# Maximum layer: every tenth group of edges picked by TensorE with one-hot columns

## The chip, the cores and the metric

The kernel runs on one NeuronCore of one Trainium2 chip. The time is the device time of one execution in microseconds; the median of three timed runs is 3849.8 us (3845.86 to 3851.27). One more execution was profiled, and all rows below come from it.

## The reference

The graph has 6250 nodes with 128 features and 206250 edges, sorted by destination. Two graph convolutions (sum over the incoming edges) are followed by a layer that takes the maximum over them:

```python
# layers 1 and 2
msg = h[src_a] * norm[:, None]
out = jax.ops.segment_sum(msg, dst_a, num_segments=n)
...
x = _layernorm(x + _L0_gnn_ref(x, edge_index, ...))
# layer 3, the maximum layer
msg = x[src] * edge_weight[:, None]
pooled = jax.nn.relu(msg @ pool_w.T + pool_b)
aggregate = jax.ops.segment_max(pooled, dst, num_segments=x.shape[0])
aggregate = jnp.maximum(aggregate, 0.0)
h = jnp.concatenate([x, aggregate], axis=-1)
out = jax.nn.relu(h @ final_w.T + final_b)
x = _layernorm(x + out)
```

The kernel multiplies the nodes by `pool_w` before the edges are touched, so the maximum layer's edge work is: fetch the row of a table for each edge, multiply it by the edge's weight, and take a running maximum that starts anew at each destination.

## The kernel before

The program is one stream per engine; the engines meet only through semaphores that are written out by hand. A loop over `k` runs the three layers (k = 0, 1: sums; k = 2: maximum). Each layer has an edge stage and then a node stage.

Edge stage of the maximum layer, `general()` with k = 2. The edges stand in 404 groups of 512 (GC = 4 chunks of P = 128 edges; the last group is padding only). For each group:
- VectorE copies the group's 4 x 128 table indices into a window `idx_win` (L1286) as soon as the gather of four groups before has landed;
- GpSimd issues four indirect DMAs of 128 rows each into one of four buffers `got` (L622);
- ScalarE multiplies the four 128 x 128 pieces by the edge weights, in place (L740);
- TensorE transposes them into `bank_a` in PSUM, so that features are the partitions and edges the columns (L928);
- VectorE runs the scan over the 512 columns, max(previous + mask, value) (L1293); `mask`, loaded by SyncE, is 0 inside a destination and a very low number where one starts; the start value is the last column of the group before;
- TensorE transposes the result back into `bank_b` (L915), ScalarE copies it to `rows` (L731), SyncE stores it to `scan_rows` (L539), 256 KB a group.

The order on each engine is fixed by the code: on TensorE the transposes of group g, then the way back of group g - 1; on ScalarE the scaling of g, then the copy of g - 1.

The edge stages of layers 1 and 2 take another way, `short()`. Part of the edges is gathered (16 chunks per turn), the others (36 chunks per turn) go through TensorE: counts of edges between table tile and cell are built with one-hot compares on VectorE (L1252, L1254: the compared row `iota` lies in PSUM as bf16) and then multiplied by the table, which is split into three bf16 parts (high, middle, low) so that their sum has the precision of f32 (L837 in layer 1, L862 in layer 2, 216 columns wide). Small matmuls of 6 columns (L850) do the gathered chunks.

A node stage works in seven turns of seven tiles of 128 nodes (TG = 7): GpSimd gathers the last row of each node's edges (L612), VectorE combines (L1315), TensorE transposes (L945) and multiplies (L950), VectorE adds and normalises (L1382, L1387, L1398, L1401, L1403, L1412; ScalarE gives the square root, L775). With k = 1 TensorE transposes the normalised nodes (L960) and makes from them the table of the maximum layer (L965; ScalarE copies it to `tab`, L783) and the half of the last product that needs no edges (L968; copied to `own`, L785). In the node stage of layer 1 (k = 0) the three bf16 parts of layer 2's table are made too: casts on ScalarE (L768, L759), subtractions on VectorE (L1335, L1341). At the start of the maximum layer VectorE writes the first four windows (L1120) and then adds a bias to `own` (L1277).

The preparation (0 to some 120 us of the span) turns the edge lists by TensorE (L805, `flips`), and VectorE derives from them the cell and low parts of the indices (L1023 to L1032).

## Time and profile before

| | |
|---|---|
| median of the timed runs | 3849.8 us |
| profiled execution | 3847.98 us |
| its span, first to last instruction | 3846.1 us |
| mean granted clock of TensorE | 0.698 of 2.4 GHz |
| busy: TensorE, VectorE, ScalarE, GpSimd | 2245.9, 1507.9, 1364.0, 2674.3 us |

Busy tenths in 40 slices of 96 us show the stages: layers 1 and 2 up to slice 18, then the maximum layer.

```profile
PE   3399999995699999763343334333433433343333
DVE  5688888884200000072222222222222222222226
ACT  4466666662100000033333333333333333333330
POOL 4566666664577777657777777777777777777765
PEclk9999999997799999885555555555555555555555
```

PE is TensorE, PEld its weight loads, DVE VectorE, ACT ScalarE, POOL GpSimd, SP SyncE. A digit of 9 is 90% or more busy. PEclk is the granted clock in tenths, so 5 is 1.2 GHz. In a row of a timeline the bracket gives the idle time before the instruction and whose work ended it; in a row of a group the numbers are busy us, mean ns of one, idle us before them.

### The profile page before, as it was taken

How to read it: one execution, taken by the hardware profiler on the slowest of the kernel's cores; microseconds unless marked ns; L12 is line 12 of the kernel's file. 1: busy time of each engine (PE TensorE's matmuls, PEld its weight loads, DVE VectorE, ACT ScalarE, POOL GpSimd, SP SyncE). 2: the span in 40 equal slices, each digit the busy share in tenths (PEclk: the TensorE clock that was granted, in tenths of full speed). 3: DMA queues.
4: the chain of work that ended last, by engine and by line, in shares of the span. 5: the costliest groups of instructions: out<-in, count | busy, mean ns of one | idle time of the engine just before them, and what ended most of it. 6: DMA issues, size and time to landing. Idle time of an engine off the chain costs nothing. (4 is left out here: it accounts for less than half of the span.)

```text
span 3846.1 us, 62837 instructions
## 1 busy us (share of the span) xinstructions
PE 2245.9 (58%) x16402; PEld 1951.4 (51%) x16402; DVE 1507.9 (39%) x4280; ACT 1364.0 (35%) x3541; POOL 2674.3 (70%) x2825
## 2 busy tenths in 40 slices
PE   3399999995699999763343334333433433343333
PEld 1288888884689989753333333333333333333333
DVE  5688888884200000072222222222222222222226
ACT  4466666662100000033333333333333333333330
POOL 4566666664577777657777777777777777777765
PEclk9999999997799999885555555555555555555555
DMA  7354555554355555524455555555545544555552
GB/s 204 108 171 169 171 178 176 174 169 143 114 205 199 205 185 206 176 70 124 131 131 131 132 131 132 130 131 133 131 130 133 130 131 130 133 131 131 130 124 73
DMA packets 290813, 561.20 MB, mean 146 GB/s; under 512 B 67733, under 2 KB 180754, under 8 KB 282754
## 3 DMA queue, kind: packets, MB, share of 16 engines
q1 hardware_dynamic: 198610, 366.36, 29.7%
q0 software_dynamic: 92080, 193.58, 20.2%
q14 instruction: 92, 0.75, 0.1%
q8 instruction: 31, 0.51, 0.1%
HBM read 345.33 MB, written 214.36 MB: 146 GB/s over the span
## 5 line engine op out<-in xcount | busy, mean ns | idle before, releaser
L622 POOL DMA_INDIRECT got<-table,idx_win x1616 | 1526.7, 945 | 527.0 <-issue 489.9
L622 POOL DMA_INDIRECT got<-table,idx_turn x992 | 945.0, 953 | 461.8 <-issue 312.6
L928 PE MATMUL bank_a<-ident,got 128*128 128x128 f32 x1616 | 450.2, 434 | 1235.1 <-ACT got L740 1231.7
L928 PEld LDWEIGHTS bank_a<-ident,got 128*128 128x128 f32 x1616 | 289.0, 217 | 1396.0 <-ACT got L740 1045.5
L1293 DVE TENSOR_TENSOR_SCAN scan<-mask,scan,bank_a 128x512 f32<-128x512 bf16 x403 | 515.9, 1280 | 914.5 <-PE bank_a L928 914.5
L740 ACT ACTIVATE got<-got,wgt_t 128x128 f32<-128x128 f32 x1616 | 515.7, 389 | 424.2 <-DMA got<-table,idx_win 424.2
L731 ACT COPY rows<-bank_b 128x512 f32<-128x512 f32 x404 | 236.7, 586 | 853.8 <-PE bank_b L915 853.8
L915 PE MATMUL bank_b<-ident,scan 128*128 128x128 f32 x1616 | 428.7, 421 | 0.5 <-DVE scan L1293 0.5
L1254 DVE TENSOR_SCALAR region<-bank_d,cell_t 128x294 bf16<-128x294 bf16 x1116 | 404.9, 363 | 3.9 <-issue 2.3
L884 PE MATMUL bank_c<-region 128*128 128x294 bf16 x1116 | 326.6, 293 | 55.8 <-DVE region L1254 52.5
L915 PEld LDWEIGHTS bank_b<-ident,scan 128*128 128x128 f32 x1616 | 351.4, 230 | 0.9 <-DVE scan L1293 0.9
L1252 DVE TENSOR_SCALAR region<-bank_d,low_t 128x128 bf16<-128x128 bf16 x1116 | 311.4, 279 | 72.5 <-PE bank_c L884 59.7
L837 PE MATMUL bank_a<-region 128*128 128x216 bf16 x2352 | 294.2, 256 | 0.0
L715 ACT CAST region<-bank_c 128x294 bf16<-128x294 f32 x576 | 232.7, 407 | 168.6 <-PE bank_c L884 159.5
L850 PE MATMUL bank_d<-region,got 128*128 128x6 f32 x1984 | 251.5, 251 | 52.3 <-issue 46.2
L837 PE MATMUL bank_a<-xin,region 128*128 128x216 bf16 x2205 | 279.7, 256 | 0.0
L850 PEld LDWEIGHTS bank_d<-region,got 128*128 128x128 f32 x1984 | 250.1, 198 | 57.9 <-issue 50.8
L1286 DVE COPY idx_win<-src_t 128x4 uint32 (+1 forms) x400 | 69.3, 173 | 518.4 <-DMA got<-table,idx_win 518.4
L715 ACT CAST xin<-bank_c 128x294 bf16<-128x294 f32 x540 | 218.9, 407 | 115.7 <-PE bank_c L884 108.6
L862 PE MATMUL bank_a<-region 128*128 128x216 bf16 x2352 | 239.5, 260 | 14.1 <-DVE region L1341 14.1
L701 ACT COPY rows<-bank_b 128x256 f32<-128x256 f32 x62 | 23.2, 375 | 626.5 <-PE bank_b L876 576.2
L1213 DVE TENSOR_TENSOR_SCAN scan<-region,scan,bank_d 128x96 f32<-128x96 bf16 x60 | 24.9, 414 | 550.6 <-PE bank_d L850 548.9
(169 smaller groups left out, 2323.5 us busy)
## 6 DMA issues: line engine op xcount, KB each, us to landing
scan_rows<-rows SPq DMA_DIRECT2D x404, 256.0 KB
mask<-max_mask SPq DMA_DIRECT2D x404, 128.0 KB, 3.8
kept_counts<-region SPq DMA_DIRECT2D x16, 2646.0 KB
region<-kept_counts SPq DMA_DIRECT2D x16, 2646.0 KB
kept_counts<-xin SPq DMA_DIRECT2D x15, 2646.0 KB
xin<-kept_counts SPq DMA_DIRECT2D x15, 2646.0 KB
got<-table,idx_win POOLq DMA_INDIRECT x1616
got<-table,idx_turn POOLq DMA_INDIRECT x992
```

The source lines that it names most:

```text
L622: nc.gpsimd.indirect_dma_start(got[:, s, c, :], None, table[k][:, :], bass.IndirectOffsetOnAxis(ap=window[:, c:c + 1], axis=0))\
L715: nc.scalar.copy(counts[h][:, :, j * WIN:(j + 1) * WIN], build[j % 2].rearrange("p (a l) -> p a l", l=WIN)).then_inc(kept[k], 1)
L740: a = nc.scalar.activation(got[:, s, c, :], got[:, s, c, :], ACT.Copy, scale=wgt_t[:, bass.ds(g * GC + c, 1)])
L837: mm = nc.tensor.matmul(bank_a[:, h, 0:DC], parts[:, q, a, :], counts[h][:, a, :], start=(a == 0 and q == 0), stop=(a == TILES - 1 and q = ...
L850: mm = nc.tensor.matmul(bank_d[:, 1, c * WIN:(c + 1) * WIN], got[:, slot, c % GC, :], hot_off[:, h, c, :], start=True, stop=True)
L862: mm = nc.tensor.matmul(bank_a[:, h, 0:DC], parts[:, q, a, :], counts[h][:, a, :], start=(a == 0 and q == 0), stop=(a == TILES - 1 and q = ...
L884: nc.tensor.matmul(build[j % 2], hot_low[:, j % 4, :], hot_cell[:, j % 4, 0:CELLS], start=True, stop=True).then_inc(built[k], 1)
L915: a = nc.tensor.transpose(bank_b[:, q, c * P:(c + 1) * P], scan[:, q, c * P:(c + 1) * P], ident[:, :])
L928: a = nc.tensor.transpose(bank_a[:, s % 2, c * P:(c + 1) * P], got[:, s, c, :], ident[:, :])
L1252: nc.vector.tensor_scalar(hot_low[:, j % 4, :], iota[:, MID:MID + P], low_t[:, bass.ds(c, 1)], None, ALU.is_equal)
L1254: nc.vector.tensor_scalar(hot_cell[:, j % 4, 0:CELLS], iota, cell_t[:, bass.ds(c, 1)], None, ALU.is_equal).then_inc(hot_ready[k], 1)
L1293: nc.vector.tensor_tensor_scan(scan[:, s % 2, :], mask[:, s, :], bank_a[:, s % 2, :], init, op0, op1).then_inc(scanned[k], 1)
```

## The change

In the maximum layer (k = 2) `mixed()` takes the place of `general()` on every engine. 403 groups remain (MIXED; the padding group is gone). They form 40 rounds (BLENDS) of ten, and three spare groups. In a round nine groups are gathered as before, with three buffers (RING) where there were four, and three PSUM banks for their transposes. The tenth group is not gathered:
- VectorE makes `digit` (four instructions of 128 x 128, one per chunk: tile number + 1 where the low seven bits of the edge's source agree); TensorE transposes them into `digits`, bf16 in PSUM;
- for each of the 49 tiles of the table VectorE compares `digits` with the tile's number, 512 columns, into one of seven buffers `hot_src`; TensorE multiplies the tile's three bf16 parts by it and adds up in `pick_bank` (147 matmuls with 512 columns). This work is spread over the nine gathered groups, five or six tiles behind each group's transposes;
- at the round's end VectorE multiplies `pick_bank` by a row of weights and scans it, with a mask row of its own; SyncE loads both rows once per round.

The three parts of the table (`parts`) are made in the node stage of layer 2: ScalarE casts the high part right behind the table's copy and the middle part (`y_mid_of`) a turn later; VectorE's subtractions stand a turn (`y_rest_of(i - 1)`) and two turns (`y_low_of(i - 2)`) later. The preparation gets one more pass (`tile_f`), thirteen more transposes with their copies (`tile_t`) and a row of numbers (`low_row`).

```diff
+BLEND = 9
+MIXED = -(-EDGES // GE)
+BLENDS = MIXED // (BLEND + 1)
+SPARE = MIXED - BLENDS * (BLEND + 1)
+RING = 3
+HOTS = 7
...
+        hot_src = part([P, HOTS, GE], BF16)
+        digit = part([P, GC, P], BF16)
+        weight_row = part([P, GE])
+        mask_row = part([P, GE], BF16)
...
+                    def window(n, q, first_group):
+                        wait(sp, scanned[k], n)
+                        ahead = q + RING - 1
+                        load_mask(first_group + ahead + (1 if ahead >= BLEND else 0), ahead % RING)
+                    def body(i, first):
+                        first_group = i * (BLEND + 1)
+                        for q in range(BLEND):
+                            window(i * BLEND + q, q, first_group)
+                            if q == 1:
+                                wait(sp, blend_scanned, i)
+                                sp.dma_start(weight_row[:, :],
+                                             w[0:1, bass.ds((first_group + BLEND) * GE, GE)].to_broadcast([P, GE]))\
+                                  .then_inc(weight_here, 16)
+                                sp.dma_start(mask_row[:, :],
+                                             m[0:1, bass.ds((first_group + BLEND) * GE, GE)].to_broadcast([P, GE]))\
+                                  .then_inc(mask_row_here, 16)
...
+                    def group(n, q):
+                        pool.wait_ge(win_ready[k], n + 1)
+                        wait_alone(pool, turned[k], n - RING + 1)
+                        fill(q % RING, idx_win[:, q % RING, :])
...
+                    def scale(g, q, uses):
+                        act.wait_ge(gathered[k][q % RING], uses * 16 * GC)
+                        for c in range(GC):
+                            a = nc.scalar.activation(got[:, q % RING, c, :], got[:, q % RING, c, :], ACT.Copy,
+                                                     scale=wgt_t[:, bass.ds(g * GC + c, 1)])
+                        a.then_inc(scaled, 1)
...
+                def y_mid_of(i):
+                    act.wait_ge(y_rest, i + 1)
+                    nc.scalar.copy(parts[:, 1, bass.ds(i * TG, TG), :], rest[:, :, :]).then_inc(y_mid, 1)
...
                         nc.scalar.copy(agg_t[:, :, :], nd).then_inc(x1_t_copied, 1)
+                        if not (isinstance(i, int) and i == 0):
+                            y_mid_of(i - 1)
                         act.wait_ge(table_out, i + 1)
                         wait(act, tab_stored, 16 * n)
+                        wait(act, y_rest, i)
                         nc.scalar.copy(tab[:, :, :], ncc).then_inc(tab_ready, 1)
+                        act.wait_ge(tab_ready, n + 1)
+                        nc.scalar.copy(parts[:, 0, bass.ds(i * TG, TG), :], tab[:, :, :]).then_inc(y_hi, 1)
                         act.wait_ge(half_out, i + 1)
                         nc.scalar.copy(own[group], nd).then_inc(half_kept, 1)
+                        if isinstance(i, int) and i == TURNS - 1:
+                            y_mid_of(i)
...
+                    def turn_over(n, q):
+                        pe.wait_ge(scaled, n + 1)
+                        wait(pe, scanned[k], n - RING + 1)
+                        for c in range(GC):
+                            a = nc.tensor.transpose(turn_bank[q % RING][:, c * P:(c + 1) * P],
+                                                    got[:, q % RING, c, :], ident[:, :])
+                        a.then_inc(turned[k], 1)
+                    def turn_digits(i):
+                        pe.wait_ge(digit_made, i + 1)
+                        for c in range(GC):
+                            a = nc.tensor.transpose(digits[:, c * P:(c + 1) * P], digit[:, c, :], ident_b[:, :])
+                        a.then_inc(digit_turned, 1)
+                    def body(i, first):
+                        first_group = i * (BLEND + 1)
+                        for q in range(BLEND):
+                            turn_over(i * BLEND + q, q)
+                            if q > 0:
+                                back(first_group + q - 1, (q - 1) % 2, scanned[k], i * BLEND + q)
+                            elif not first:
+                                back(first_group - 1, 1, blend_scanned, i)
+                            else:
+                                pe.wait_ge(y_done, TURNS)
+                            for t in share(q):
+                                pe.wait_ge(hot_made, i * TILES + t + 1)
+                                for n in range(3):
+                                    a = nc.tensor.matmul(pick_bank, parts[:, n, t, :], hot_src[:, t % HOTS, :],
+                                                         start=(t == 0 and n == 0), stop=(t == TILES - 1 and n == 2))
+                                a.then_inc(hot_used, 1)
+                        if not (isinstance(i, int) and i == BLENDS - 1):
+                            turn_digits(i + 1)
+                        back(first_group + BLEND - 1, 0, scanned[k], i * BLEND + BLEND)
...
+                step(nc.vector.tensor_scalar(tile_f, src_i[:, :, :], 1.0 / P, 1.0, ALU.mult, ALU.add))
...
+                    def make_digits(i):
+                        wait(dve, digit_turned, i)
+                        for c in range(GC):
+                            at = bass.ds((i * (BLEND + 1) + BLEND) * GC + c, 1)
+                            a = nc.vector.tensor_scalar(digit[:, c, :], low_row[:, :], low_t[:, at], tile_t[:, at],
+                                                        ALU.is_equal, ALU.mult)
+                        a.then_inc(digit_made, 1)
+                    def sources(i, q):
+                        if q == 0:
+                            dve.wait_ge(digit_turned, i + 1)
+                        for t in share(q):
+                            wait(dve, hot_used, i * TILES + t - HOTS + 1)
+                            nc.vector.tensor_scalar(hot_src[:, t % HOTS, :], digits, t + 1.0, None, ALU.is_equal)\
+                               .then_inc(hot_made, 1)
+                    def gathered_scan(n, g, q, uses):
+                        dve.wait_ge(turned[k], n + 1)
+                        dve.wait_ge(mask_here[k][q % RING], uses * 16)
+                        wait(dve, turned_back[k], g - 1)
+                        wait(dve, scanned[k], n)
+                        nc.vector.tensor_tensor_scan(scan[:, q % 2, :], mask[:, q % RING, :], turn_bank[q % RING],
+                                                     start_of(g, q % 2), op0, op1).then_inc(scanned[k], 1)
+                    def body(i, first):
+                        first_group = i * (BLEND + 1)
+                        for q in range(BLEND):
+                            n, uses = i * BLEND + q, i * (BLEND // RING) + q // RING + 1
+                            sources(i, q)
+                            wait_alone(dve, gathered[k][q % RING], uses * 16 * GC)
+                            window(first_group + q + RING + (1 if q + RING >= BLEND else 0), q)
+                            if q == 0:
+                                wait(dve, blend_scanned, i)
+                            gathered_scan(n, first_group + q, q, uses)
+                            if q == BLEND // 2 and not (isinstance(i, int) and i == BLENDS - 1):
+                                make_digits(i + 1)
+                        dve.wait_ge(hot_used, (i + 1) * TILES)
+                        dve.wait_ge(weight_here, 16 * (i + 1))
+                        nc.vector.tensor_tensor(pick_bank, pick_bank, weight_row[:, :], ALU.mult).then_inc(weighted, 1)
+                        dve.wait_ge(weighted, i + 1)
+                        dve.wait_ge(mask_row_here, 16 * (i + 1))
+                        dve.wait_ge(scanned[k], i * BLEND + BLEND)
+                        wait(dve, turned_back[k], first_group + BLEND - 1)
+                        nc.vector.tensor_tensor_scan(scan[:, 1, :], mask_row[:, :], pick_bank, scan[:, 0, GE - 1:GE],
+                                                     op0, op1).then_inc(blend_scanned, 1)
...
+                    make_digits(0)
+                    for q in range(RING):
+                        window(q, q)
+                    dve.wait_ge(half_kept, TURNS)
+                    for n in range(TURNS):
+                        g = slice(n * TG, (n + 1) * TG)
+                        nc.vector.tensor_tensor(own[:, g, :], own[:, g, :],
+                                                bias[:, 2:3, :].to_broadcast([P, TG, F]), ALU.add)\
+                           .then_inc(half_biased, 1)
+                    blends(dve, body, rest)
...
+                def y_rest_of(i):
+                    dve.wait_ge(y_hi, i + 1)
+                    nc.vector.tensor_tensor(rest[:, :, :], tab[:, :, :], parts[:, 0, bass.ds(i * TG, TG), :],
+                                            ALU.subtract).then_inc(y_rest, 1)
+                def y_low_of(i):
+                    dve.wait_ge(y_mid, i + 1)
+                    nc.vector.tensor_tensor(parts[:, 2, bass.ds(i * TG, TG), :], rest[:, :, :],
+                                            parts[:, 1, bass.ds(i * TG, TG), :], ALU.subtract).then_inc(y_done, 1)
...
                     for j in range(TG):
                         nc.vector.bn_aggr(mv[:, j, :], stats[:, j, :]).then_inc(mv_made, 1)
+                    if k == 1 and not (isinstance(i, int) and i < 2):
+                        y_low_of(i - 2)
                     dve.wait_ge(sd_made, m + 1)
                     nc.vector.reciprocal(rstd[:, :], sd[:, :]).then_inc(rstd_made, 1)
...
                     a.then_inc(normed if k == 1 else tab_ready, 1)
+                    if k == 1 and not (isinstance(i, int) and i == 0):
+                        wait(dve, y_done, i - 1)
+                        y_rest_of(i - 1)
+                    if k == 1 and isinstance(i, int) and i == TURNS - 1:
+                        y_low_of(i - 1)
+                        dve.wait_ge(y_done, i)
+                        y_rest_of(i)
+                        y_low_of(i)
```

On TensorE, at the start of the maximum stage, there stood (bank_a holds the transposes of the gathered rows, bank_b the way back, bank_d now `digits` and `pick_bank`):

```order
L928 MATMUL bank_a<-ident,got 128x128 x8
L915 MATMUL bank_b<-ident,scan 128x128 x4
L928 MATMUL bank_a<-ident,got 128x128 x4
L915 MATMUL bank_b<-ident,scan 128x128 x4
L928 MATMUL bank_a<-ident,got 128x128 x4
L915 MATMUL bank_b<-ident,scan 128x128 x4
```

and now stands, with the end of the first round behind the gap:

```order
L1127 MATMUL bank_d<-ident_b,region 128x128 x4
L1119 MATMUL bank_a<-ident,got 128x128 x4
L1143 MATMUL bank_d<-region 128x512 x15
L1119 MATMUL bank_a<-ident,got 128x128 x4
L1111 MATMUL bank_b<-ident,scan 128x128 x4
L1143 MATMUL bank_d<-region 128x512 x15
L1119 MATMUL bank_c<-ident,got 128x128 x4
L1111 MATMUL bank_b<-ident,scan 128x128 x4
L1143 MATMUL bank_d<-region 128x512 x18
...
L1143 MATMUL bank_d<-region 128x512 x18
L1127 MATMUL bank_d<-ident_b,region 128x128 x4
L1111 MATMUL bank_b<-ident,scan 128x128 x4
```

Between the transposes of a group and those of the next there are now 15 or 18 matmuls, and the round ends with the digits of the next one and the way back of the ninth group.

On VectorE, from the last turn of layer 2's node stage to the start of the maximum stage, there stood:

```order
L1403 RECIPROCAL rstd<-sd 128x7
L1412 TENSOR_SCALAR region<-res,mv,rstd 128x128 x7
L1175 COPY node_win<-last_idx 128x7 x2
L1120 COPY idx_win<-src_t 128x4 x4
L1277 TENSOR_TENSOR own<-own,bias 128x896 x7
```

and now stands (L1652 and L1647 are `y_low_of` and `y_rest_of`, L1532 the digits, L1524 the windows, L1542 the compares):

```order
L1711 BN_AGGR mv<-region 128x2 x7
L1652 TENSOR_TENSOR region<-region 128x896
L1715 RECIPROCAL rstd<-sd 128x7
L1724 TENSOR_SCALAR region<-res,mv,rstd 128x128 x7
L1647 TENSOR_TENSOR region<-tab,region 128x896
L1652 TENSOR_TENSOR region<-region 128x896
L1647 TENSOR_TENSOR region<-tab,region 128x896
L1652 TENSOR_TENSOR region<-region 128x896
L1406 COPY node_win<-last_idx 128x7 x2
L1532 TENSOR_SCALAR region<-low_row,low_t,tile_t 128x128 x4
L1524 COPY idx_win<-src_t 128x4 x3
L1590 TENSOR_TENSOR own<-own,bias 128x896 x7
L1542 TENSOR_SCALAR region<-bank_d 128x512 x5
```

The windows for GpSimd, which stood right behind the last normalisation, now stand behind four subtractions and the digits.

## Rows read from the trace of the kernel before

**Rows 1.** Busy time and clock of two stretches: us, each engine, clock, DMA, GB/s.
```profile
120.00:960.00 840.00, 738.62 (x6863) 649.54 (x6863) 649.14 (x2487) 489.98 (x1208) 524.26 (x545) 0.97 0.49 163
...
1740.00:3740.00 2000.00, 787.01 (x3200) 627.50 (x3200) 581.03 (x798) 745.80 (x2004) 1511.58 (x1603) 0.50 0.51 131
```

**Rows 2.** The costliest groups of the page: line, engine, xcount, busy, mean ns, idle.
```profile
L622 POOL DMA_INDIRECT got<-table,idx_win x1616 | 1526.7, 945 | 527.0 <-issue 489.9
...
L928 PE MATMUL bank_a<-ident,got 128*128 128x128 f32 x1616 | 450.2, 434 | 1235.1 <-ACT got L740 1231.7
...
L1293 DVE TENSOR_TENSOR_SCAN scan<-mask,scan,bank_a 128x512 f32<-128x512 bf16 x403 | 515.9, 1280 | 914.5 <-PE bank_a L928 914.5
L740 ACT ACTIVATE got<-got,wgt_t 128x128 f32<-128x128 f32 x1616 | 515.7, 389 | 424.2 <-DMA got<-table,idx_win 424.2
L731 ACT COPY rows<-bank_b 128x512 f32<-128x512 f32 x404 | 236.7, 586 | 853.8 <-PE bank_b L915 853.8
```

**Rows 3.** Order of time, end of the maximum stage: start us, us, instruction.
```profile
3740.99 0.94 POOL L622 DMA_INDIRECT got<-table,idx_win  x1 [0.30 <-issue]
...
3746.37 1.28 ACT L740 ACTIVATE got<-got,wgt_t 128x128 f32<-128x128 f32 x4 [3.16 <-DMA got<-table,idx_win]
```

**Rows 4.** Order of time, start of the maximum stage.
```profile
1717.90 0.91 ACT L783 COPY tab<-bank_c 128x896 f32<-128x896 f32 x1 [3.45 <-PE bank_c L965]
...
1720.57 0.91 ACT L785 COPY own<-bank_d 128x896 f32<-128x896 f32 x1 [1.76 <-PE bank_d L968]
1721.51 7.10 DVE L1277 TENSOR_TENSOR own<-own,bias 128x896 f32<-128x896 f32 x7 [8.68 <-ACT own L785]
1722.81 1.61 POOL L622 DMA_INDIRECT got<-table,idx_win  x1 [34.58 <-DMA table<-tab]
...
1728.73 0.95 POOL L622 DMA_INDIRECT got<-table,idx_win  x1 [0.30 <-issue]
...
1731.26 1.28 ACT L740 ACTIVATE got<-got,wgt_t 128x128 f32<-128x128 f32 x4 [9.78 <-DMA got<-table,idx_win]
```

**Rows 5.** Order of time on TensorE, second layer, edge stage.
```profile
1188.49 1.84 PE L850 MATMUL bank_d<-region,got 128*128 128x6 f32 x8 [3.41 <-issue]
1190.19 3.94 PE L862 MATMUL bank_a<-xin,region 128*128 128x216 bf16 x21
...
1205.30 3.49 PE L862 MATMUL bank_a<-region 128*128 128x216 bf16 x36
...
1209.45 2.10 PE L862 MATMUL bank_a<-region 128*128 128x216 bf16 x21
```

**Rows 6.** Order of time, node stage of the second layer.
```profile
1691.62 1.83 PE L950 MATMUL bank_b<-wt,agg_t 128*128 128x128 f32 x14 [1.11 <-ACT agg_t L755]
...
1699.25 0.93 PE L945 MATMUL bank_a<-ident,agg 128*128 128x128 f32 x7
...
1701.29 1.83 PE L950 MATMUL bank_b<-wt,agg_t 128*128 128x128 f32 x14 [1.11 <-ACT agg_t L755]
1701.47 0.20 DVE L1403 RECIPROCAL rstd<-sd 128x7 f32<-128x7 f32 x1 [0.49 <-ACT sd L775]
```

**Rows 7.** Order of time on VectorE, first layer, compares.
```profile
505.41 0.28 DVE L1252 TENSOR_SCALAR region<-bank_d,low_t 128x128 bf16<-128x128 bf16 x1
...
505.60 0.36 DVE L1254 TENSOR_SCALAR region<-bank_d,cell_t 128x294 bf16<-128x294 bf16 x1
...
505.88 0.28 DVE L1252 TENSOR_SCALAR region<-bank_d,low_t 128x128 bf16<-128x128 bf16 x1
```

**Rows 8.** Groups by line and form on VectorE, node stage of the first layer.
```profile
L1335 DVE TENSOR_TENSOR region<-own,region 128x896 f32<-128x896 f32 x2 | 2.2, 1092 | 0.2
```

**Rows 9.** Busy time and clock of two stretches of the second layer.
```profile
1060.00:1600.00 540.00, 500.42 (x4929) 488.10 (x4928) 36.80 (x109) 14.24 (x54) 408.31 (x433) 0.94 0.58 200
...
1189.00:1192.00 3.00, 3.00 (x18) 2.71 (x18) 0.00 (x0) 0.00 (x0) 2.09 (x4) 0.50 0.16 44
```

**Rows 10.** Order of time on VectorE, preparation.
```profile
56.93 1.03 DVE L1032 TENSOR_SCALAR region<-region 128x1664 f32<-128x1664 f32 x1
```

177 lines of the change are left out of this document (153 added, 24 removed).

## The prediction

> **What bounds the kernel now.** I read the page first, then a table of stretches, then the order of time inside the stage that changes, and last the stages that already do what the change adds. The maximum layer's edge stage runs from about 1722 to 3755 us of the span. In [rows 1] 2000 us of it hold 1603 gather issues of GpSimd; TensorE is busy 787 us of them at a granted clock of 0.50, VectorE 581 and ScalarE 746. Nobody but GpSimd is near its limit. One issue takes 945 ns [rows 2] and the next starts 0.30 us later, whether or not anybody has asked for it: 2000 / 1603 = 1.248 us each, four to a group of 512 edges, 4.99 us per group. The idle time of the other four engines is in each case a wait along the chain gather, scale, transpose, scan, transpose back, copy, with GpSimd at its head [rows 2]. So the stage is 1616 issues long, and an issue removed is worth 1.248 us as long as nobody else becomes the last.
>
> **What the change removes.** 403 groups in place of 404, 40 of them (every tenth) without gathers: 363 x 4 = 1452 issues in place of 1616. 164 x 1.248 = 204.7 us less on GpSimd. The group that goes at the end holds padding only, and its gather is slow: the last issue begins at 3740.99 and ends 0.94 later, ScalarE gets the rows at 3746.37, 4.4 us on [rows 3], where the first group of the stage took 1.6 us (1728.73 + 0.95 to 1731.26, [rows 4]). The last real group is partly padding; I take 2 us off the tail (ends 0 and 2.8).
>
> **What it adds per round of ten groups.** A round takes GpSimd 36 x 1.248 = 44.9 us. The others must fit into that, against 49.9 us before.
> TensorE: 49 tiles x 3 parts = 147 matmuls with 512 moving bf16 columns. The trace has none of this width; the nearest are the 216-column bf16 matmuls of the second layer. At full clock 36 of them take 3.49 us and 21 take 2.10 [rows 5], so 0.0927 each, 0.429 ns per column, 0.220 us for 512, 32.3 us for 147. At the low clock 21 take 3.94 us [rows 5], 0.188 each, 0.44 us for 512. To these come 20 sets of four transposes (nine in, ten back, one for the digits). In the node stage seven take 0.93 us [rows 6]: at most 0.53 us a set, and less where the end of one set lies under the next, so 9 to 10.6 us. At the round's end TensorE must also stand still: the copy of group 9's rows (0.59) and the scaling of the next group (4 x 0.32 = 1.28, [rows 2]) follow each other on ScalarE before the next transpose can start, with hand-overs some 2.2 us. Sum 43.5 to 45.1 us: a tie with GpSimd, slightly below.
> VectorE: 49 compares of 512 columns, from PSUM in bf16. The nearest rows are those of the first layer, 128 and 294 columns, 0.28 and 0.36 us long, begun 0.19 and 0.28 us apart [rows 7]. Both differences give 0.5 ns per column, so 0.39 us apart at 512 (0.47 if nothing overlaps; about 0.66 if the wide one ran at the pace of the f32 subtraction, 896 columns in 1.09 us, [rows 8]). 49 x 0.39 = 19 us, ten scans of 1.28, nine window copies of 0.17, a product of about 0.7 and four digit steps of 0.28 at most: 35 us, or 39 with 0.47. It has seven buffers for compares, so it can work ahead of TensorE by more than one share of five or six tiles. It fits.
> ScalarE: 9 x 1.28 + 10 x 0.59 = 17.4 us. It fits. SyncE issues one 256 KB and one 128 KB load more per round and ten mask loads as before; traffic goes from 131 to some 145 GB/s, and the second layer carries 200 [rows 9].
> The gather ring shrinks from four buffers to three. A buffer is wanted again 15.0 us after its gather began and is given back after 5.0 (issue) + 1.6 (landing, [rows 4]) + 1.3 + about 1, so 9 us; 6 us of room, which also covers the 2.2 us stop. So the ring costs nothing; with that room gone each stop would cost up to 2 us.
>
> **Clock of TensorE.** In the second layer TensorE works through nearly without a pause at the upper level (2.4 GHz) until it waits for a gather. After the 3.41 us pause before 1188.49 [rows 5] the stretch from 1189 to 1192 shows 0.50, the 1.2 GHz level, and by 1205.30 the matmuls are back at the upper pace [rows 5, 9]. Over 540 us the clock is 0.94 there [rows 9], so 12%, 65 us, ran at the lower level, with 14 pauses of 1.4 us or more like the one shown: 4.6 us each. The new stop of 2.2 us per round lies among these. 4.6 us at half speed lose 2.3 us of work: TensorE's round becomes 43.5 + 2.3 = 45.8 to 47.4 when it happens, and stays under 45.1 when not. With transposes on both sides of the stop I take it to happen in a minority of rounds, and price the excess over 44.9 at 0.2 us a round, 8 us; ends 0 and 2.5 us a round, 0 and 100 us.
>
> **GpSimd's own pace.** When VectorE adds the bias into the kept half (sum of two SBUF tiles, 7 x 1.09 us) the first gather issue takes 1.61 us and not 0.94 [rows 4]. The scans, with one input in PSUM, leave it at 0.94. The change's compares and scans read PSUM too; only the four digit instructions per round read SBUF alone. I give this nothing; at 0.3 us a round it would be 12 us, which the range holds.
> The Trainium skill, in "GPSIMD Engine Reference", section "Specifications", says that GpSimd shares its SBUF interfaces with VectorE and is disturbed by VectorE instructions in a two-port mode or with two SBUF inputs. The trace agrees for the bias sum. By that rule the digit instructions, from SBUF in bf16, could be such too, and the page's sum would be mine plus up to those 12 us.
>
> **The node stage of the second layer.** Per turn of seven tiles VectorE now has two more subtractions, 1.09 us each [rows 8], and ScalarE two more casts, some 0.93 each by its copies of that size [rows 4]. VectorE sets this stage: from 1691.62 to 1701.29, 9.67 us a turn, with 0.49 us of waiting for the square root [rows 6], which the late subtraction fills. So 1.7 to 1.9 us per turn, in the turns where both stand and where VectorE is last: about 8 us (ends 4 and 12). ScalarE goes from 4.9 to 6.8 us per turn and stays behind VectorE's 11.5.
> At its end VectorE writes the windows now, not right after its last normalisation, but behind the last parts. Their chain: the copy of the table at 1717.90 + 0.91, the cast of the high part 0.95, subtraction 1.1, ScalarE's cast 0.95, after its copy that ends at 1721.48 [rows 4], subtraction 1.1, four digit steps and a copy about 1.2: 1725.0. GpSimd started at 1722.81 when the table had landed [rows 4]: 2.2 us later, and 0.3 for one more issue beside the bias sum. 2.5 us.
> **The preparation.** One more pass over 128 x 1664 on VectorE, 1.03 us [rows 10]; thirteen more transposes and copies run while VectorE still waits for gathers there. 1 us.
>
> **Sum,** against the profiled execution's 3847.98 us (span 3846.1, 1.9 around it; the median of the timed runs, 3849.8, is 1.8 above): 3848.0 - 204.7 - 2 + 8 + 8 + 2.5 + 1 = 3660.8. Forecast 3661 us, 4.9% less.
>
> **Rivals.**
> 1. TensorE becomes the bound because of its stop and of the lower clock after it. For it: the sum is a tie, and 4.6 us at the low level per pause is what the second layer shows. Against it: there the pause is followed by eight small matmuls of 6 columns [rows 5] before the wide ones come, and the shorter pauses left the clock up. Rounds of 46 to 47.5 us: 3653 + 40 x (1.1 to 2.6) = 3697 to 3757.
> 2. VectorE becomes the bound. If the wide compare runs at one column per cycle (0.66), a round takes 32.3 + 12.8 + 1.5 + 0.7 + 1.3 = 48.6: 3653 + 148 = 3801. Against it: the slope in [rows 7] is half of that. The hand-overs of 49 buffers per round with TensorE could cost the same way, less.
> 3. Slower. TensorE stays at 1.2 GHz through the stage, as it does now at 0.50 [rows 1]. Then 147 x 0.44 + 20 x about 0.95 + 2.2 = 86 us a round, 3653 + 40 x 41 = 5300 us. It decides from a round of 49.8 us, which is 10 us in every 50 at the low level. Against it: in such a round TensorE would never be without work, and in the second layer steady work brought the upper level back [rows 5]; the first layer, with compares feeding matmuls as here, stands at 0.97 [rows 1].
> 4. Slightly below the forecast, the node stage and the clock costing nothing: 3645.
>
> **How the numbers follow.** Forecast 0.52 (its own range 3648 to 3685), rival 1 0.26, rival 2 and other hand-over losses short of the old time 0.11, rival 3 0.05, rival 4 0.06. A measurement of this kernel can tell 0.2%, 8 us. Faster 0.94, same 0.01, slower 0.05. The range goes from 3642 to 3748: it takes in most of rival 1 and leaves rivals 2 and 3 out.
>
> **What would show it.** GpSimd's issues still 1.25 us apart through a round, and no wait of GpSimd for the transposes: step one. The 512-column matmul at 0.22 us, the compare 0.39 apart. TensorE's clock above 0.9 in the stage. A stop of about 2.2 us once in 45 us. The last turns of the node stage 11.5 us apart and the first gather of the stage about 10 us later than before. Wrong would be a round above 45.5 us, and then the engine without pauses in it names the rival.

## The result and the profile after

| | before | after |
|---|---|---|
| median, us (runs) | 3849.75 (3845.86 to 3851.27; 4) | 3655.12 (3652.59 to 3659.72; 4) |
| profiled execution, us | 3848.0 | 3654.6 |
| its span, us | 3846.1 | 3652.8 |
| granted TensorE clock, mean | 0.698 | 0.946 |

The ratio is 0.9497, 95% interval 0.9481 to 0.9514: 5.0% faster. The forecast was 3661, its range 3642 to 3748.

The costliest groups of the page of the changed kernel (columns as in [rows 2]), and below them the stretch that holds most of the maximum layer's edge stage (length; busy time of TensorE, its weight loads, VectorE, ScalarE, GpSimd; clock; DMA share; GB/s):

```profile
L720 POOL DMA_INDIRECT got<-table,idx_win x1452 | 1376.6, 948 | 483.2 <-issue 367.1
L1143 PE MATMUL bank_d<-region 128*128 128x512 bf16 x5718 | 1337.9, 384 | 8.8 <-issue 0.4
...
L1542 DVE TENSOR_SCALAR region<-bank_d 128x512 bf16<-128x512 bf16 x1960 | 705.2, 415 | 53.6 <-PE bank_d L1143 35.2
...
1740.00:3540.00 1800.00, 1654.91 (x8888) 926.44 (x9050) 1288.56 (x2910) 685.18 (x1837) 1360.58 (x1442) 0.98 0.54 145
```

GpSimd's row is the one of [rows 2] with 164 issues less; its mean is 948 ns and not 945, and one single issue, shown below, makes the difference. TensorE, 787 us busy at a clock of 0.50 in [rows 1], is now busy for 1655 of 1800 us at 0.98, and VectorE for 1289. Both still fit beside 1442 issues in 1800 us, 1.248 us each: GpSimd's pace is unchanged. The end of one round, in order of time (start, length, engine, line; in brackets the idle time before and its releaser):

```profile
2506.19 4.05 PE L1143 MATMUL bank_d<-region 128*128 128x512 bf16 x18
2506.28 0.94 POOL L720 DMA_INDIRECT got<-table,idx_win  x1 [0.30 <-issue]
...
2511.03 0.59 ACT L874 COPY rows<-bank_b 128x512 f32<-128x512 f32 x1 [4.05 <-PE bank_b L1111]
2511.10 1.28 DVE L1575 TENSOR_TENSOR_SCAN scan<-region,scan,bank_d 128x512 f32<-128x512 bf16 x1
2511.59 1.28 ACT L880 ACTIVATE got<-got,wgt_t 128x128 f32<-128x128 f32 x4
2512.30 1.72 DVE L1542 TENSOR_SCALAR region<-bank_d 128x512 bf16<-128x512 bf16 x5
2512.99 0.65 PE L1119 MATMUL bank_a<-ident,got 128*128 128x128 f32 x4 [2.08 <-ACT got L880]
```

The stop of TensorE is there: ScalarE copies group 9's rows, then scales the next group, and only then do the transposes start, 2.08 us late. The stops before and behind this one end at 2467.97 and 2558.01: 45.02 us a round, where 36 issues take 44.93. The five compares take 1.72 us, so they start 0.33 us apart; 18 matmuls take 4.05 and 15 take 3.40, 0.217 each.

Where the 193.4 us of the profiled executions went, by GpSimd's first and last issue of each stage:

| stretch | before | after | difference |
|---|---|---|---|
| start to first gather of layer 1 | 129.3 | 128.6 | -0.7 |
| from there to the first node gather of layer 2 | 1493.1 | 1493.6 | +0.5 |
| node stage of layer 2, to the first gather of the maximum layer | 100.5 | 110.0 | +9.6 |
| maximum layer, first to last gather | 2018.2 | 1818.0 | -200.2 |
| last gather to first gather of the last stage | 14.0 | 11.6 | -2.4 |
| the rest of the span | 91.1 | 91.0 | -0.1 |

The stretch from the first to the last gather would have given 164 x 1.248 = 204.7. What is missing stands in its first rows. The start of the stage (to be held against [rows 4]):

```profile
1729.19 1.09 DVE L1652 TENSOR_TENSOR region<-region 128x896 bf16<-128x896 f32 x1 [1.58 <-ACT region L920]
...
1731.24 0.30 DVE L1524 COPY idx_win<-src_t 128x4 uint32<-128x4 uint32 x3
...
1731.45 7.10 DVE L1590 TENSOR_TENSOR own<-own,bias 128x896 f32<-128x896 f32 x7
1732.21 7.16 POOL L720 DMA_INDIRECT got<-table,idx_win  x1 [40.88 <-DVE idx_win L1524]
1739.67 0.94 POOL L720 DMA_INDIRECT got<-table,idx_win  x1 [0.30 <-issue]
```

As forecast, the windows (L1524) stand behind the last part (L1652), so GpSimd waits for them and no longer for the table. But the first issue takes 7.16 us and ends 0.8 us after the bias sum, where before the same sum lay beside issues of 1.61 [rows 4], 1.70 and 1.70. From the trace of the kernel before, a stretch of the second layer's node stage and the last two of these:

```profile
1663.39 1.92 DVE L1315 SCALAR_TENSOR_TENSOR agg<-got,has,own 128x128 f32<-128x128 f32 x7
1663.43 2.69 POOL L612 DMA_INDIRECT got<-col_rows,node_win  x1 [0.30 <-issue]
...
1724.72 1.70 POOL L622 DMA_INDIRECT got<-table,idx_win  x1 [0.30 <-issue]
1726.73 1.70 POOL L622 DMA_INDIRECT got<-table,idx_win  x1 [0.30 <-issue]
```

All slow issues looked at have one thing in common: they end 0.8 us behind the end of a VectorE instruction that reads two tiles in SBUF. It is so for all 21 issues of over 1.05 us in the changed kernel from the second layer's node stage on. The seven instructions of the bias sum start 1.0 us apart and are 1.09 long, and by that (an estimate) the issues of 1.61, 1.70 and 1.70 end 0.8 us behind the second, the fourth and the sixth. The issues of 2.69 and 7.16 end behind the seventh of a series: they were held through instructions that had not begun when they started.

### The profile page after: what moved, and what is told of

Same layout as the page of the kernel before. It is cut to its first block, busy times and chain, and to the rows that moved or that the text cites. A ratio compares the mean times of both kernels' runs of the same rounds, so it can differ in the third digit from the quotient of the medians.

```text
span 3652.8 us, 79229 instructions
## 1 busy us (share of the span) xinstructions
PE 3125.6 (86%) x22125; PEld 2257.7 (62%) x22287; DVE 2233.2 (61%) x6414; ACT 1319.6 (36%) x3403; POOL 2528.7 (69%) x2661
## 4 chain that ended last, share of the span: by engine, by line
PE 63%; issue 10%; DMA 8%; DVE 7%; POOL 7%; ACT 3%; DVEq 1%; ACTq 0%; SPq 0%; POOLq 0%
PE bank_d L1143 23%; PE bank_a L1030 12%; PE bank_a L1005 9%; POOL got L720 6%; DMA got<-table,idx_win 6%; PE bank_d L1018 6%; PE bank_c L1052 4%; PE bank_b L1111 3%; PE bank_a L1119 2%; ACT got L880 2%; PE bank_c L1119 2%; DVE region L1485 1%; DMA region<-dst_rows,head_idx 1%; POOL got L710 1%; PE bank_b L1044 1%
## 5 line engine op out<-in xcount | busy, mean ns | idle before, releaser
L720 POOL DMA_INDIRECT got<-table,idx_win x1452 | 1376.6, 948 | 483.2 <-issue 367.1
L1143 PE MATMUL bank_d<-region 128*128 128x512 bf16 x5718 | 1337.9, 384 | 8.8 <-issue 0.4
L1143 PEld LDWEIGHTS bank_d<-region 128*128 128x128 bf16 x5880 | 582.7, 99 | 632.3 <-issue 26.0
L1542 DVE TENSOR_SCALAR region<-bank_d 128x512 bf16<-128x512 bf16 x1960 | 705.2, 415 | 53.6 <-PE bank_d L1143 35.2
L880 ACT ACTIVATE got<-got,wgt_t 128x128 f32<-128x128 f32 x1452 | 463.8, 390 | 313.8 <-DMA got<-table,idx_win 312.5
L1553 DVE TENSOR_TENSOR_SCAN scan<-mask,scan,bank_a 128x512 f32<-128x512 bf16 x241 | 308.4, 1279 | 191.2 <-PE bank_a L1119 191.0
L1111 PE MATMUL bank_b<-ident,scan 128*128 128x128 f32 x1612 | 247.7, 277 | 0.5 <-DVE scan L1553 0.5
L1119 PE MATMUL bank_a<-ident,got 128*128 128x128 f32 x968 | 151.6, 280 | 102.7 <-ACT got L880 101.8
```

Of the source, the lines that this page charges most:

```text
L720: nc.gpsimd.indirect_dma_start(got[:, s, c, :], None, table[k][:, :], bass.IndirectOffsetOnAxis(ap=window[:, c:c + 1], axis=0))\
L880: a = nc.scalar.activation(got[:, q % RING, c, :], got[:, q % RING, c, :], ACT.Copy, scale=wgt_t[:, bass.ds(g * GC + c, 1)])
L1111: a = nc.tensor.transpose(bank_b[:, b, c * P:(c + 1) * P], scan[:, b, c * P:(c + 1) * P], ident[:, :])
L1143: a = nc.tensor.matmul(pick_bank, parts[:, n, t, :], hot_src[:, t % HOTS, :], start=(t == 0 and n == 0), stop=(t == TILES - 1 and n == 2))
L1542: nc.vector.tensor_scalar(hot_src[:, t % HOTS, :], digits, t + 1.0, None, ALU.is_equal)\
```

## The experiments

Ratios are to the kernel before, timed beside each kernel. Each kernel is the changed one but for its edit. "Stage" is the time from the first to the last gather of the maximum layer in its trace, 1818.0 us in the changed kernel; "node" the stretch before it, from the first node gather of layer 2, 110.0.

| kernel | median, us | ratio, 95% interval | node | stage |
|---|---|---|---|---|
| changed | 3655.1 | 0.9497 (0.9481 to 0.9514) | 110.0 | 1818.0 |
| bias sum late | 3651.4 | 0.9490 (0.9474 to 0.9506) | 109.7 | 1811.4 |
| no parts | 3643.2 | 0.9465 (0.9449 to 0.9481) | 101.4 | 1817.2 |
| parts in the same turn | 3713.8 | 0.9650 (0.9634 to 0.9666) | 166.3 | 1817.8 |
| one part multiplied | 3657.2 | 0.9508 (0.9493 to 0.9524) | 108.9 | 1817.8 |
| 9 matmuls more | 3662.9 | 0.9504 (0.9487 to 0.9521) | 109.3 | 1817.9 |
| 27 matmuls more | 3816.0 | 0.9901 (0.9883 to 0.9919) | 111.8 | 1969.4 |
| scale first | 3661.6 | 0.9503 (0.9486 to 0.9520) | 111.1 | 1821.3 |
| scale first, 27 more | 3755.6 | 0.9744 (0.9727 to 0.9761) | 110.0 | 1913.5 |
| windows early | 3662.8 | 0.9509 (0.9495 to 0.9524) | 107.1 | 1820.8 |
| both | 3656.7 | 0.9495 (0.9482 to 0.9508) | 109.6 | 1811.7 |
| both, scale first | 3654.5 | 0.9489 (0.9476 to 0.9502) | 107.7 | 1813.0 |
| three one-hot buffers | 3686.6 | 0.9570 (0.9555 to 0.9584) | 109.9 | 1846.6 |

Stages that no edit touches differ from one execution to the next: the first node gather of layer 2 comes between 1622.2 and 1629.3 us. For edits worth less than 8 us the two last columns decide, not the median. GpSimd's pace differs a little too: with issues of over 1.27 us between starts left out, the stage's issues start 1.2508 us apart in the executions of "no parts", "scale first" and "scale first, 27 more", 1.250 in "windows early" and "three one-hot buffers", and 1.248 in all others, evenly through the stage. Over 1451 distances that is some 3.5 and 2.3 us. What sets it is open; "both, scale first" holds the same edit as "scale first" and ran at 1.248.

**The bias sum behind the rounds.** In VectorE's program of the maximum layer:

```diff
                     for q in range(RING):
                         window(q, q)
+                    blends(dve, body, rest)
                     dve.wait_ge(half_kept, TURNS)
...
-                    blends(dve, body, rest)
```

> The bias sum (7 x 1.09 us on VectorE, two SBUF inputs) stands behind the rounds and not ahead of them. Theory A: it is this sum that holds GpSimd's first gather issue for 7.16 us. Then the first issue takes 0.94 us, the stage's other issues start some 6.2 us earlier, and the time falls from 3655 to about 3649 us; the sum itself lies where VectorE waits for the last rows. Rival B: the first issue is slow by itself, being the first into this table. Then it still takes over 5 us and the time stays at 3655 us (or rises by up to 7 where the sum now stands).

Its start of the stage, in order of time:

```profile
1732.51 1.75 DVE L1542 TENSOR_SCALAR region<-bank_d 128x512 bf16<-128x512 bf16 x5 [0.49 <-PE bank_d L1127]
1732.69 0.94 POOL L720 DMA_INDIRECT got<-table,idx_win  x1 [42.75 <-DVE idx_win L1524]
1733.94 0.94 POOL L720 DMA_INDIRECT got<-table,idx_win  x1 [0.30 <-issue]
```

With compares (one input, in PSUM) beside it the first issue takes 0.94. The stage takes 1811.4 us, 6.6 less, and 1451 distances of 1.248 are 1810.8: the whole stage now runs at GpSimd's pace. So the 7.16 us issue belongs to the sum, and the 40 rounds themselves cost under 1 us together. By the median it is 3.8 us less, not to be told from nothing.

**Windows early; both; both with the scale first.** The three first windows written ahead of the last parts:

```diff
                     a.then_inc(normed if k == 1 else tab_ready, 1)
+                    if k == 1 and isinstance(i, int) and i == TURNS - 1:
+                        for q in range(RING):
+                            nc.vector.tensor_copy(idx_win[:, q, :], src_t[:, q * GC:(q + 1) * GC])\
+                               .then_inc(win_ready[2], 1)
...
                     make_digits(0)
-                    for q in range(RING):
-                        window(q, q)
```

> The three windows of gather indices of the first round are copied ahead of the last parts of the node stage, not behind them; the bias sum stays where the changed kernel has it. Theory A (GpSimd is slowed for as long as VectorE sums two SBUF tiles): the first gather starts at the landing of the table, near 1729.5 and 2.7 us earlier than the 1732.2 of the changed kernel, but the bias sum ends where it ended, so several issues of 1.6 us or one of 7 lie beside it and the last gather starts 1 to 4 us earlier than before this edit; ratio to the kernel before 0.948 to 0.950. Theory B (only the first issue of a stage is slow, whatever VectorE does): an issue of 7.2 us again, last gather 2.7 us earlier, ratio 0.949.

> Both edits: windows ahead of the last parts, and the bias sum behind the rounds. Theory A (VectorE's sum of two SBUF tiles is what slows the issue): first gather at about 1729.5, its first issues touched only by the last subtractions of the parts (up to 1.7 us in place of 0.94), the last gather 7 to 9 us earlier than in the changed kernel; ratio 0.9470 to 0.9485. Theory B (a first issue that comes behind a long pause is slow by itself): the first issue takes 7 us again and the ratio is 0.949.

> e3_both, and ScalarE scales the next round's first group ahead of the ninth group's copy. In e10_scale_first this alone did nothing, since GpSimd sets the round. Theory A: nothing here either, within 4 us of e3_both. Rival: with the start cleared the rounds' small excess shows and is gone with the shorter stop, 4 us less than e3_both.

The start of the stage with the windows early:

```profile
1736.45 1.08 POOL L720 DMA_INDIRECT got<-table,idx_win  x1 [38.14 <-DMA table<-tab]
...
1737.67 7.09 DVE L1588 TENSOR_TENSOR own<-own,bias 128x896 f32<-128x896 f32 x7
...
1737.84 7.74 POOL L720 DMA_INDIRECT got<-table,idx_win  x1 [0.30 <-issue]
```

Now the first issue is short and the second, begun 0.17 us after the start of the sum, takes 7.74. So it is not the first issue behind a long pause that is slow, but the one beside the sum. The node stretch is 2.9 us shorter and the stage 2.8 longer. Only 0.7 of the 2.8 comes from the slow issues; the rest is the pace of this execution, 1.250 us an issue. So the edit is worth some 2 us, within theory A's 1 to 4, and the median cannot show it. Together with the late bias sum the issues are short (0.94 to 1.77) and the stage is 1811.7 and 1813.0; the node stretch is 2.3 us shorter in one of the two traces (107.7) and not in the other (109.6). The ratio of "both", 0.9495 (0.9482 to 0.9508), lies above the 0.9470 to 0.9485 that was expected, though its interval reaches into that range. With the scale first it is 2.2 us less, within the 4 us of theory A. None of these kernels is measurably faster than the changed one. The profiled execution of "both" reached layer 2's node gathers at 1627.6 and not at 1622.2, in stages no edit touches.

**No parts.** The casts, the subtractions and their waits are left out, so the multiplied parts are not those of the table; TensorE waits for the kept half ahead of the digits.

```diff
-                        act.wait_ge(tab_ready, n + 1)
-                        nc.scalar.copy(parts[:, 0, bass.ds(i * TG, TG), :], tab[:, :, :]).then_inc(y_hi, 1)
...
-                    if k == 1 and not (isinstance(i, int) and i == 0):
-                        wait(dve, y_done, i - 1)
-                        y_rest_of(i - 1)
```

> The three bf16 parts of the maximum layer's table are not made: no casts, no subtractions in the second layer's node stage, and TensorE multiplies what the parts held from the layer before. Theory A: the parts cost what the trace of the changed kernel shows, 6.7 us in the node stage and 2.7 us until the first gather issue: 3655 - 9.4 = 3646 us, less if the first issue now meets the bias sum otherwise. Rival B: they lie under other work (ScalarE's square root, TensorE's f32 matmuls) and the 6.7 us come from elsewhere: 3655 to 3652 us.

Its start of the stage:

```profile
1723.25 7.10 DVE L1584 TENSOR_TENSOR own<-own,bias 128x896 f32<-128x896 f32 x7 [7.86 <-ACT own L946]
...
1724.58 1.58 POOL L720 DMA_INDIRECT got<-table,idx_win  x1 [34.59 <-DMA table<-tab]
1726.46 1.70 POOL L720 DMA_INDIRECT got<-table,idx_win  x1 [0.30 <-issue]
1728.47 1.70 POOL L720 DMA_INDIRECT got<-table,idx_win  x1 [0.30 <-issue]
1730.47 0.94 POOL L720 DMA_INDIRECT got<-table,idx_win  x1 [0.30 <-issue]
```

The node stretch takes 101.4 us, so the parts cost 8.6 there; the late start is theirs. GpSimd waits for the table again, and beside the same sum its issues take 1.58, 1.70 and 1.70, as before the change. The stage takes 1817.2 all the same: these issues cost 2.2 us more than 0.94 each and not 6.2, but 1.2509 us an issue takes the gain back in this execution. So the sum slows issues in one of two ways. What the traces show of the difference: every issue of over 7 us began within 0.8 us of the sum's start (0.17 and 0.76), every first one of 1.6 began 1.3 us behind it, when the second of its seven instructions ran. For shorter instructions that is no rule: in the node stage of the changed kernel an issue at 1666.18 began 1.20 us into seven instructions of 1.92 us in all and was held to the end of the seventh. What decides is open.

**Parts in the same turn.** The subtractions and the middle cast of a group of seven tiles right behind its table copy, no turn later:

```diff
-                    if k == 1 and not (isinstance(i, int) and i == 0):
-                        wait(dve, y_done, i - 1)
-                        y_rest_of(i - 1)
+                    if k == 1:
+                        wait(dve, y_done, i)
+                        y_rest_of(i)
+                        y_low_of(i)
```

> The two subtractions of a turn's parts stand at the end of that same turn on VectorE and not one and two turns later. Theory A: VectorE then waits in every turn for the copy of the table, its cast and the middle part's cast (about 4 + 1 + 1 + 1 us behind the last normalisation), and everything it does for the next turn waits with it: 6 turns x 5 to 8 us = 30 to 48 us, 3685 to 3703 us. Rival B: the waits fall where VectorE waited anyway for TensorE or for gathers: under 10 us, 3655 to 3665 us.

One turn of its node stage:

```profile
1674.88 1.90 DVE L1719 TENSOR_SCALAR region<-res,mv,rstd 128x128 f32<-128x128 f32 x7
...
1682.97 0.91 ACT L945 COPY tab<-bank_c 128x896 f32<-128x896 f32 x1 [3.45 <-PE bank_c L1191]
1683.91 0.94 ACT L947 CAST region<-tab 128x896 bf16<-128x896 f32 x1
...
1684.95 1.09 DVE L1644 TENSOR_TENSOR region<-tab,region 128x896 f32<-128x896 f32 x1 [8.18 <-ACT region L947]
...
1687.05 1.09 DVE L1649 TENSOR_TENSOR region<-region 128x896 bf16<-128x896 f32 x1 [1.00 <-ACT region L920]
...
1695.80 1.89 DVE L1719 TENSOR_SCALAR region<-res,mv,rstd 128x128 f32<-128x128 f32 x7
```

VectorE waits 8.18 us for the cast (transposes, matmuls, table copy, cast) and 1.00 for the next one, and a turn takes 20.9 us where it takes 11.1 (L1724 at 1696.91 and 1707.97 in the changed kernel). That is 9.8 us a turn, and the 56.3 measured are six such turns, nearly. Both theories missed: the first had the mechanism but not its size, since all of the chain behind the normalisation stands bare. So the placement of the subtractions a group later is what keeps the parts at 8.6 us.

**One part multiplied.** TensorE runs 49 of the 147 matmuls of a round, so only the high part is picked:

```diff
-                                for n in range(3):
+                                for n in range(1):
```

> Only the high part of the table is multiplied: 49 matmuls of 512 columns per round in place of 147, so TensorE has 21 us less to do in each round. Theory A: GpSimd paces the round at 36 x 1.248 = 44.9 us. The time stays at 3655 us, within 4 us. Rival B: TensorE, its stop at the round's end and its lower clock are part of the 45.0 us: then the round falls and the time with it, by 10 us or more.

```profile
1745.00:3530.00 1785.00, 1107.09 (x5110) 646.22 (x5111) 1246.53 (x2893) 684.74 (x1827) 1349.11 (x1431) 0.82 0.54 146
```

TensorE loses 21 us of work in every round and the stage takes 1817.8, as before the edit. Nor does the clock, down to 0.82, cost anything then.

**9 and 27 matmuls more a round.** For the first tile of each of the nine shares one (or three) further matmuls of 512 columns into a bank that nobody reads:

```diff
+                                for n in range(3 if t == share(q)[0] else 0):
+                                    nc.tensor.matmul(bank_c[:, 1, :], parts[:, n % 3, t, :], hot_src[:, t % HOTS, :],
+                                                     start=True, stop=True)
```

> TensorE does 9 more matmuls of 512 columns per round (one with each share, into a bank that nobody reads), 9 x 0.217 = 1.95 us. Theory A: TensorE alone would need 42.5 us for a round (31.9 of matmuls, 8.5 of transposes, 2.1 of stop) against GpSimd's 44.9, so 2.4 us are free, less 0.6 for the lower clock: the time stays within 5 us of 3655 us. Rival B: nothing is free: 40 x 1.95 = 78 us more, 3733 us.

> 27 more matmuls of 512 columns per round, 5.85 us. Theory A: TensorE becomes the bound; 2.4 us of the 5.85 are still hidden, so a round takes 48.4 us, some more where the clock is low after the stop: 3655 + 40 x (3.4 to 4.0) = 3791 to 3815 us. Rival B, nothing free: 3655 + 234 = 3889 us. Rival C, more free than I count because waits move: under 3770 us.

With nine (9 x 0.217 = 2.0 us) the stage is unchanged; the median is 7.8 us above that of the changed kernel, more than the 5 expected, but the kernel before was slower beside it too, and the ratio is 0.9504. With 27 (5.9 us) the stage is 151.4 us longer, 3.8 a round. Three stops of TensorE in the kernel with 27, the matmuls behind the first, and a long stretch of the stage:

```profile
2435.29 0.65 PE L1119 MATMUL bank_a<-ident,got 128*128 128x128 f32 x4 [2.09 <-ACT got L880]
...
2437.47 4.48 PE L1146 MATMUL bank_d<-region 128*128 128x512 bf16 x15
...
2485.36 0.65 PE L1119 MATMUL bank_a<-ident,got 128*128 128x128 f32 x4 [2.08 <-ACT got L880]
...
2533.74 0.65 PE L1119 MATMUL bank_a<-ident,got 128*128 128x128 f32 x4 [2.08 <-ACT got L880]
...
1745.00:3530.00 1785.00, 1705.01 (x9234) 943.04 (x9235) 1215.87 (x2652) 601.10 (x1676) 1244.46 (x1318) 0.99 0.50 134
```

TensorE now sets the round, and there are two kinds. The second round shown takes 48.38 us. Less 5.86 this gives 42.5 us for TensorE alone, at full clock and with its stop, 2.4 under GpSimd's 44.9. The first takes 50.07: behind its stop the clock is low for a while (0.66 from 2435 to 2440), and 15 matmuls take 4.48 us and not 3.40. From the second round to the last but one 13 of 38 are such, and the mean of the 38 is 48.96. So the slack of the changed kernel is 0.7 us in a round with such a dip of the clock and 1.8 us on the average (an estimate: its dips need not be as frequent as here).

**ScalarE scales the next group first.** The copy of the ninth group's rows moved behind the first scaling of the next round, so that TensorE's transposes wait for one step and not two:

```diff
                             elif not first:
+                                keep_rows(first_group - 2, 0, i * ((BLEND + 1) // 2) - 1)
                                 keep_rows(first_group - 1, 1, i * ((BLEND + 1) // 2) - 1)
-                        keep_rows(first_group + BLEND - 1, 0, i * ((BLEND + 1) // 2) + BLEND // 2)
```

> ScalarE scales the first group of the next round before it copies the rows of the ninth group. Theory A: TensorE's stop of 2.08 us at the round's end is the chain of that copy (0.59) and the scaling (1.28); it shrinks to about 1.0 us, what the product and the tenth group's scan on VectorE leave, and the stretches at half clock vanish or get rarer. GpSimd paces the round, so the time stays at 3655 us, within 4 us. Rival B: the stop comes from the tenth group's scan and stays at 2 us.

> The order of the run before on ScalarE and the 27 more matmuls together. With TensorE as the bound the stop counts: theory A gives a round 1.1 us shorter than with the 27 alone, 0.5 more if the half clock vanishes: 44 to 64 us less than that run, about 3740 to 3765 us. Rival B (the stop is the scan's): the same time as the 27 alone.

Alone it gains nothing, as the stop is hidden. The stage is 3.3 us longer, which is the pace of this execution, 1.2508 us an issue and not 1.2485. Where TensorE is the bound the same edit takes 55.9 us off the stage (1969.4 to 1913.5), 1.4 a round. The wait is then 1.17 us and not 2.08:

```profile
2461.47 0.65 PE L1113 MATMUL bank_b<-ident,scan 128*128 128x128 f32 x4 [1.17 <-DVE scan L1580]
2508.93 0.65 PE L1113 MATMUL bank_b<-ident,scan 128*128 128x128 f32 x4 [1.17 <-DVE scan L1580]
...
1745.00:3530.00 1785.00, 1739.63 (x9528) 968.04 (x9529) 1248.50 (x2743) 622.20 (x1730) 1283.68 (x1358) 1.00 0.52 138
```

That is 0.91 us a round. The rest is the clock: it stands at 1.00, no round of 50 us is left, and the same 38 rounds take 47.38 to 47.47 us each (48.38 - 0.91 = 47.47). So the dips belong to the stop: they came behind stops of 2.08 us, not every time, and are gone with stops of 1.17. The stop and its dips are real and cost nothing in the changed kernel because GpSimd is last, by 1.8 us on the average.

**Three buffers for the one-hots.**

```diff
-HOTS = 7
+HOTS = 3
```

> Three buffers for the one-hots in place of seven. Theory A (VectorE's compares, 0.33 us apart, are twice as fast as TensorE's three matmuls per tile, 0.65, and a scan of 1.3 us is the longest thing between them): with three buffers TensorE runs out of one-hots during every scan, some 2 x 0.65 = 1.3 us covered, so about 0 to 0.5 us a round lost, within TensorE's 2.4 us of slack: the same time within 6 us. Rival (hand-overs cost): a wait of about 0.3 us at each scan and copy, 9 to 18 a round, 3 to 5 us a round against 2.4 of slack: 40 to 100 us more, ratio 0.96 to 0.976.

Both missed: 28.6 us more in the stage, 0.7 a round. In its trace GpSimd waits 26.2 us longer than its usual 0.30 us, in 20 places; the other 2.3 are the pace of this execution. Compares in its trace:

```profile
2482.89 0.42 DVE L1542 TENSOR_SCALAR region<-bank_d 128x512 bf16<-128x512 bf16 x1 [1.34 <-PE bank_d L1143]
2483.54 0.42 DVE L1542 TENSOR_SCALAR region<-bank_d 128x512 bf16<-128x512 bf16 x1 [0.22 <-PE bank_d L1143]
2484.19 0.42 DVE L1542 TENSOR_SCALAR region<-bank_d 128x512 bf16<-128x512 bf16 x1 [0.22 <-PE bank_d L1143]
```

VectorE is in step with TensorE, one compare per three matmuls (0.65 us), and cannot work ahead. Two rounds, by the stops, take 46.06 and 45.31 us; the first begins with 15 matmuls in 4.79 us in place of 3.40, at the lower clock. The waits of TensorE's matmuls and weight loads for VectorE's compares that the trace lists come to 0.5 us a round (0.2 in the changed kernel). A likely account, not shown, is that they add to the dips of the clock until the slack is used up in some rounds; how the 0.7 divides between the two was not separated.

## Why the prediction came out

The measured 3655.1 lies 6 us below the forecast, in its own range of 3648 to 3685. By its steps:

- **The bound and what an issue is worth: right.** 164 issues removed, and with the bias sum out of the way the stage is 1451 times 1.248 us to within 0.6 us.
- **The tail: right.** -2 was taken, -2.4 measured; ScalarE gets the last rows 3.2 us behind the last issue (5.4 in [rows 3]).
- **TensorE's round: right in its parts.** 0.220 us a matmul from the slope of [rows 5], 0.217 measured; the stop 2.2 and 2.08. The sum 43.5 to 45.1 was too high; 42.5 follows from the run with 27 matmuls more. The transposes were priced at 9 to 10.6 us and take some 8.5 (42.5 - 31.9 - 2.1). With a dip of the clock the round is 44.2 (50.07 - 5.86), where 45.8 to 47.4 was foreseen.
- **VectorE: right, and on the careful side.** 0.33 us apart against 0.39, far from the 0.66 of rival 2.
- **The round's excess: over-priced.** 0.2 us a round, 8 us, was taken; the low end, 0, came. The stretch's clock of 0.98 means that TensorE spent 4% of it at the lower level, 1.8 us a round, where half the work, 0.9 us, is lost on average. The dip itself is what was foreseen, in a minority of rounds (13 of 38 with the 27 matmuls more, where it can be counted): 15 matmuls of the first groups take up to 5.09 us in place of 3.40. Its size was over-priced: it costs 1.7 us (50.07 - 48.38) and not 2.3, and a slack of 2.4 takes that, so nothing is left over.
- **GpSimd beside the bias sum: the step that failed.** 0.3 us for one more issue beside the sum was in the account of the node stage's end. It cost 6.2 us on one issue (7.16 in place of 0.94), some 4 more than the three slow issues of before (0.67 + 0.76 + 0.76). The row of 1.61 in [rows 4] was taken as the price, but it was the price of one place in the sum and not of the sum. The trace of the kernel before held the other case as well: the issue of 2.69 us at 1663.43, begun 0.04 us after the start of seven such instructions and held to the end of the last. By that row 7 us was possible. The rule of the Trainium skill that the prediction cited ("GPSIMD Engine Reference", "Specifications": VectorE instructions with two SBUF inputs disturb GpSimd) agrees: each of these issues started or ran beside such an instruction. The digit instructions, which the prediction thought the same rule might cover and for which it kept 12 us in its range, slowed nothing: with them in each round the stage keeps GpSimd's pace to 0.6 us.
- **The node stage: mechanism right, size nearly.** Turns 11.1 us apart, with one of 12.4 (forecast 11.5), last normalisation 6.7 us later (forecast 8), then 2.7 us more to the first gather (forecast 2.2). The run without parts puts 8.6 us on all of it.
- **The preparation: over-priced.** 1 us was taken; the first gather of layer 1 came 0.7 us earlier, within what this start varies (128.6 to 133.2 in the changed kernels).
- **The rivals.** TensorE did not become the bound (rival 1), but 1.8 us a round on the average is what stood between: 27 matmuls more made it so. VectorE (rival 2) was far from it, unless its lead over TensorE is taken away. The clock did not stay at 0.50 (rival 3), as the steady work of [rows 5] suggested. Rival 4, nothing lost at all, was 3645.

Two errors offset each other: the excess of the rounds and the preparation came out 9 us under their price, the start of the stage some 4 us over. The total is closer than its terms.

## What to carry to other kernels

Where one engine issues transfers at a fixed pace, work moved to the others is free up to their slack per round, and not beyond; adding dummy instructions until the time moves measures that slack, if the mean of many rounds is taken and not one round. A product of another engine's chain is best consumed a turn later in an in-order queue: the same subtractions, placed at once, cost 65 us and not 8.6. Before a stage of GpSimd's gathers starts, look at what VectorE does at that moment; a sum of two SBUF tiles belongs anywhere else, though here that was worth no more than the measurement can tell.

## What the hardware showed

- A gather issue of GpSimd took 7.16 us (seven further traces have the same number) and 7.74 when it began within 0.8 us of the start of a VectorE sum of two SBUF tiles (seven instructions, 7.10 us), and ended 0.8 us after that sum; issues begun 1.3, 3.2 and 5.2 us into it took 1.58 to 1.70. Every slow issue looked at ended 0.8 us behind an instruction of VectorE with two SBUF inputs. Beside scans and compares with an input in PSUM they took 0.94.
- The pace of these issues was 1.248 us in most executions, 1.250 or 1.2508 in others, constant through 1800 us; what sets it is open.
- A VectorE compare of 512 columns from PSUM into bf16 is 0.42 us long and starts every 0.33 us.
- Transposes in f32 between bf16 matmuls, with a stop of 2.08 us once in 45, left TensorE's clock at 0.98 over 1800 us; with a third of the matmuls it fell to 0.82. With 27 matmuls more and a stop of 1.17 us it stood at 1.00; with a stop of 2.08, 13 of 38 rounds had a dip that cost 1.7 us each.
- Untouched stages ahead of the change differed by up to 7 us between executions (first node gather of layer 2 at 1622.2 to 1629.3).
